# Splitting an expert's weights straight from the resident weight array instead of from a per-unit copy

### What does this kernel compute?

```python
B, S, D = 32, 128, 128          # 4096 tokens of 128 features
E, F = 8, 512                   # experts, hidden width
def ffn(x, router_w, router_b, w1, w2):
    route = softmax(x @ router_w + router_b, axis=1)
    max_prob = route.max(axis=1, keepdims=True)
    max_ind = route.argmax(axis=1)
    out = zeros_like(x)
    for e in range(E):
        a, g = split(x @ w1[e], 2, axis=1)      # w1[e]: 128 x 1024
        y = (silu(a) * g) @ w2[e]               # w2[e]: 512 x 128
        out = where((max_ind == e)[:, None], y, out)
    return out * max_prob
# x = x + attention(...);  x = x + ffn(layernorm(x))
```

### What was edited?

ScalarE and VectorE read the pair's expert number into a register of their own at the start of the step, and take the weights from `w1s` at that register's address. SyncE copies weights to `wexp` only for singles: the copies of the 15 used pairs are gone, and the first single's copy is held until the second layer of the fifteenth unit is done. Buffers and semaphores are numbered anew for singles.

```diff
@@ -214,7 +214,6 @@
         l_ctxk = [sem(f"l_ctxk{i}") for i in range(NG // 2)]
         l_ctxt = [sem(f"l_ctxt{i}") for i in range(NG // 2)]
         l_w1 = [sem(f"l_w1{i}") for i in range(NW)]
-        l_w1opt = [sem(f"l_w1opt{u}") for u in range(OPT)]
         l_w1s = sem("l_w1s")
         s_rows = sem("s_rows")
 
@@ -293,9 +292,7 @@
 
         def expert_loaded(u):
 
-            if u < OPT:
-                return l_w1opt[u], 16
-            return l_w1[(u - OPT) % NW], 16 * ((u - OPT) // NW + 1)
+            return l_w1[(u - NP) % NW], 16 * ((u - NP) // NW + 1)
 
         def rows_loaded(u):
             if u < OPT:
@@ -326,17 +323,15 @@
 
             def load_expert(u):
 
-                def split(v):
-                    sp.wait_ge(v_wlo, v + 1)
-
-                if u >= NW:
-                    if is_pair(u - NW):
-                        where_used(sp, used, u - NW, split)
-                    else:
-                        sp.wait_ge(p_gate, banks_before(u - NW + 1))
+                j = u - NP
+                if j == 0:
+                    sp.wait_ge(l_w1s, 64)
+                    sp.wait_ge(p_y, NP - NW)
+                if j >= NW:
+                    sp.wait_ge(p_gate, banks_before(u - NW + 1))
                 e = sp.value_load(unit_expert[0:1, u:u + 1], min_val=0, max_val=E - 1)
                 loaded, _ = expert_loaded(u)
-                sp.dma_start(wexp[:, u % NW, :], w1s[:, bass.ds(e * (2 * F), 2 * F)]).then_inc(loaded, 16)
+                sp.dma_start(wexp[:, j % NW, :], w1s[:, bass.ds(e * (2 * F), 2 * F)]).then_inc(loaded, 16)
 
             load_x(0)
             sp.dma_start(cst[:, 0:C_TRI], const[:, 0:C_TRI]).then_inc(l_const, 16)
@@ -374,8 +369,7 @@
                 sp.dma_start(x1_rows.rearrange("(l b) c -> l b c", b=B)[:, GB * g:GB * g + GB, :],
                              group(x1, g)).then_inc(s_rows, 16)
             used = load_units(sp)
-            sp.wait_ge(l_w1s, 64)
-            for u in range(UNITS):
+            for u in range(NP, UNITS):
                 where_used(sp, used, u, load_expert)
 
         @block.gpsimd
@@ -545,13 +539,13 @@
                 else:
                     act.activation(ht[:, odd, :], ps_ht[odd][:, 0:P], ACT.Copy).then_inc(a_ht, 1)
 
-            def weights_hi(u):
-
-                if is_pair(u):
-                    act.wait_ge(*expert_loaded(u))
-                    if u >= NH:
-                        act.wait_ge(p_gate, banks_before(u - NH + 1))
-                    act.activation(whi[:, u % NH, :], wexp[:, u % NW, :], ACT.Copy).then_inc(a_whi, 1)
+            def weights_hi(u, e):
+
+                if u <= OPT:
+                    act.wait_ge(l_w1s, 64)
+                if u >= NH:
+                    act.wait_ge(p_gate, banks_before(u - NH + 1))
+                act.activation(whi[:, u % NH, :], w1s[:, bass.ds(e * (2 * F), 2 * F)], ACT.Copy).then_inc(a_whi, 1)
 
             def silu(i):
                 def part(u):
@@ -570,12 +564,14 @@
             def step(newest):
 
                 k = newest - 2
+                if k + 2 < NP:
+                    e = act.value_load(unit_expert[0:1, k + 2:k + 3], min_val=0, max_val=E - 1)
                 where_used(act, used, k, silu(0))
                 if k < NP:
                     where_used(act, used, k, silu(1))
                 where_used(act, used, k + 1, copy_input)
                 if k + 2 < NP:
-                    weights_hi(k + 2)
+                    weights_hi(k + 2, e)
                     scale_rows(k + 2)
                 else:
                     where_used(act, used, k + 2, scale_rows)
@@ -906,13 +902,12 @@
                         dve.wait_ge(p_gate, banks_before(u - 1))
                     dve.tensor_tensor(htlo[:, odd, :], ps_ht[odd][:, 0:2 * P], hthi[:, odd, :].bitcast(F32), ALU.subtract).then_inc(v_htlo, 1)
 
-            def weights_lo(u):
-
-                if is_pair(u):
-                    dve.wait_ge(a_whi, u + 1)
-                    if u >= NH:
-                        dve.wait_ge(p_gate, banks_before(u - NH + 1))
-                    dve.tensor_tensor(wlo[:, u % NH, :], wexp[:, u % NW, :], whi[:, u % NH, :].bitcast(F32), ALU.subtract).then_inc(v_wlo, 1)
+            def weights_lo(u, e):
+
+                dve.wait_ge(a_whi, u + 1)
+                if u >= NH:
+                    dve.wait_ge(p_gate, banks_before(u - NH + 1))
+                dve.tensor_tensor(wlo[:, u % NH, :], w1s[:, bass.ds(e * (2 * F), 2 * F)], whi[:, u % NH, :].bitcast(F32), ALU.subtract).then_inc(v_wlo, 1)
 
             def result(u):
 
@@ -926,12 +921,14 @@
             def step(newest):
 
                 k = newest - 2
+                if k + 2 < NP:
+                    e = dve.value_load(unit_expert[0:1, k + 2:k + 3], min_val=0, max_val=E - 1)
                 where_used(dve, used, k - 2, result)
                 where_used(dve, used, k, gates)
                 if k + 1 < NP:
                     where_used(dve, used, k + 1, input_lo)
                 if k + 2 < NP:
-                    weights_lo(k + 2)
+                    weights_lo(k + 2, e)
 
             def no_step():
                 dve.sem_inc(v_wlo, 1)
@@ -1096,7 +1093,7 @@
                     pe.wait_ge(v_u, max(banks_before(n - 1), banks_before(NP)))
                     for ps, c0, full in ((ps_a[odd], 0, p_a), (ps_gate[odd], FC, p_gate)):
                         for c in range(FC):
-                            last = pe.matmul(ps[:, c * P:(c + 1) * P], wexp[:, n % NW, (c0 + c) * P:(c0 + c + 1) * P], ht[:, odd, :],
+                            last = pe.matmul(ps[:, c * P:(c + 1) * P], wexp[:, (n - NP) % NW, (c0 + c) * P:(c0 + c + 1) * P], ht[:, odd, :],
                                              start=True, stop=True)
                         last.then_inc(full, 1)
 
```

### What did one profiled run look like?

The page is one execution under the profiler, slowest core; times in us unless marked ns, Lnnn a source line. Parts: engine busy times, 40 slices in busy tenths (PEclk is TensorE's granted clock), DMA queues, the critical chain, the costliest instruction groups (busy, mean ns, idle before and its releaser), DMA issues.

```text
span 176.3 us, 3889 instructions
## 1 busy us (share of the span) xinstructions
PE 153.3 (87%) x1099; PEld 133.3 (76%) x1099; DVE 111.4 (63%) x372; ACT 88.3 (50%) x210; POOL 107.2 (61%) x130
## 2 busy tenths in 40 slices
PE   0896998888899599990979999999999999999980
PEld 0685897776473246630979999999999999999970
DVE  2186899988867898203567676667767777543330
ACT  2236899675510006013576776766667677333410
POOL 0335648885546000177777777777788788777633
PEclk9999999999999789879699999999999999999999
DMA  5999999953030500493445555545433344411100
GB/s 164 249 313 300 289 285 426 413 244 139 6 123 0 226 22 4 195 326 111 145 134 165 184 165 165 170 168 168 144 121 119 141 163 165 167 55 44 47 25 20
DMA packets 10059, 28.69 MB, mean 163 GB/s; under 512 B 2373, under 2 KB 2768, under 8 KB 9393
## 3 DMA queue, kind: packets, MB, share of 16 engines
q1 hardware_dynamic: 7858, 23.98, 38.3%
q0 software_dynamic: 2176, 4.40, 9.4%
HBM read 14.15 MB, written 4.39 MB: 105 GB/s over the span
## 4 chain that ended last, share of the span: by engine, by line
PE 51%; DVE 16%; issue 8%; DMA 7%; ACT 7%; SPq 4%; POOL 3%; POOLq 1%; DVEq 0%; ACTq 0%
PE banks L1112 17%; PE banks L1089 9%; PE banks L1090 8%; PE banks L1091 8%; ACT prob L493 5%; PE banks L1099 4%; DMA xs<-in_x 4%; DMA rows<-x_rows,gather_at 3%; DVE bn L650 3%; PE banks L1072 2%; DVE banks L621 2%; DVE x L655 1%; PE banks L1001 1%; DVE bn L600 1%; DVE a L860 1%
## 5 line engine op out<-in xcount | busy, mean ns | idle before, releaser
L429 POOL DMA_INDIRECT rows<-x_rows,gather_at x34 | 36.7, 1079 | 27.3 <-DVE gather_at L878 17.2
L436 POOL DMA_INDIRECT out_rows<-rows,scatter_at x34 | 39.4, 1160 | 13.2 <-issue 9.6
L1089 PE MATMUL banks<-hthi,whi 128*128 128x256 f32 x120 | 35.9, 299 | 1.9 <-DVE htlo L907 1.9
L898 DVE TENSOR_TENSOR u<-banks,sa 128x512 f32<-128x512 f32 x34 | 23.5, 691 | 20.4 <-PE banks L1091 13.7
L1090 PE MATMUL banks<-hthi,wlo 128*128 128x256 f32 x120 | 34.5, 287 | 0.0
L1091 PE MATMUL banks<-htlo,whi 128*128 128x256 f32 x120 | 34.5, 287 | 0.0
L1112 PE MATMUL banks<-w2s,u 128*128 x272 | 33.6, 275 | 0.2 <-issue 0.2
L1112 PEld LDWEIGHTS banks<-w2s,u 128*128 128x128 f32 x272 | 31.9, 192 | 0.4 <-issue 0.4
L562 ACT ACTIVATE sa<-banks 128x512 f32<-128x512 f32 x30 | 17.9, 597 | 20.3 <-DVE u L898 11.0
L915 DVE TENSOR_TENSOR wlo<-wexp,whi 128x1024 fp32r<-128x1024 f32 x15 | 18.4, 1225 | 12.6 <-ACT whi L554 7.0
L1089 PEld LDWEIGHTS banks<-hthi,whi 128*128 128x128 f32 x120 | 23.6, 197 | 2.3 <-DVE htlo L907 2.3
(11 more groups left out here) (114 smaller groups left out, 230.8 us busy)
## 6 DMA issues: line engine op xcount, KB each, us to landing
wexp<-w1s SPq DMA_DIRECT2D x19, 512.0 KB, 3.0
w1s<-in_w SPq DMA_DIRECT2D x4, 1024.0 KB, 17.3
x_rows<-x SPq DMA_DIRECT2D x8, 264.0 KB, 2.3
xs<-in_x SPq DMA_DIRECT2D x8, 256.0 KB, 7.4
w2s<-in_w SPq DMA_DIRECT2D x1, 2048.0 KB, 25.5
ctxt<-in_ctx_t SPq DMA_DIRECT2D x4, 308.0 KB, 7.1
ctxk<-in_ctx_k SPq DMA_DIRECT2D x4, 308.0 KB
rows<-x_rows,gather_at POOLq DMA_INDIRECT x34, 3.3
```

What stands on the lines that cost most here:

```text
L429: pool.indirect_dma_start(rows[:, t, :], None, x1_rows, bass.IndirectOffsetOnAxis(gather_at[:, t:t + 1], 0)).then_inc(loaded, 16)
L436: pool.indirect_dma_start(out, bass.IndirectOffsetOnAxis(scatter_at[:, t:t + 1], 0), rows[:, t, 0:D], None, bounds_check=TOKENS - 1, oob_i ...
L898: dve.tensor_tensor(rows_u[:, odd, i * F:(i + 1) * F], ps_gate[at][:, :], sa[:, at, :], ALU.mult).then_inc(v_u, 1)
L1089: pe.matmul(to, hi[:, cols], hthi[:, odd, :], start=True, stop=False)
```

### What were the times without the change?

| | before |
|---|---|
| median of 3 runs (lowest to highest) | 176.52 us (176.14 to 178.37) |
| profiled execution, its own time | 178.07 us |
| its span in the profile | 176.3 us |
| granted TensorE clock, mean | 0.97 |
| TensorE matmul busy | 153.3 us (87%) |
| VectorE busy | 111.4 us (63%) |
| GpSimd busy | 107.2 us (61%) |
| ScalarE busy | 88.3 us (50%) |
| `wexp<-w1s` copies | 19 of 512 KB, median 3.0 us to landing |

### Did it help?

Faster: a run takes 1.3% less time than it did.

| | before | after |
|---|---|---|
| median, executions taken together | 178.07 us (20) | 175.35 us (20) |
| lowest to highest | 176.14 to 181.03 us | 174.11 to 178.62 us |
| ratio after to before, 95% interval | | 0.9873 [0.9842, 0.9903] |
| span of the profiled execution | 176.3 us | 173.1 us |
| TensorE matmul busy | 153.3 us | 149.7 us |

The change makes the kernel 1.3% faster; of 178.07 us that is 2.3 us. (The medians over all 20 executions stand 2.7 us apart; the ratio leaves out those that ran slow at a lower granted clock.)

The account below looks back on a forecast made before the run. TensorE was taken to set the pace where the change acts, with GpSimd capping the gain at about 2.9 us. Gains of 2.1 and 0.4 us gave 176.5 - 2.5 = 174.0 us, range 172.8 to 176.2.

Parts of the forecast that it names:

- the steady stretch gains nothing: TensorE's full matmul row, 95 to 166 us, 4.88 us a pair: taking away the pairs' weight copies gains nothing there.
- the first pair's rows arrive 2.7 us earlier: Start of the expert layer: the first unit's gather, 5.97 us to land against a median of 3.3, lands about 2.7 us earlier.
- VectorE's own start then leaves 2.1 us of it at the first real matmul: First real matmul: starts near 82.0 instead of 84.09 us, 2.1 us earlier, after VectorE's low parts and one more register load.
- the slow clock behind it would give back 0.4 us: Stretch at granted clock 0.61: part may go with TensorE's shorter wait, 0 to 1.2 us, taken as 0.4.
- the sum for TensorE, 2.5 us: TensorE's total gain: 2.1 us at the first real matmul and 0.4 us from the slow clock.
- GpSimd caps the gain at about 2.9 us: Kernel's end: GpSimd's start does not move, so beyond about 2.9 us a faster TensorE gains nothing.
- the register loads are absorbed: New loads, some 0.5 us each, should fit ScalarE's idle 0.41 and 0.84 us before a pair's first and second SiLU.
- VectorE's 5.59 us ahead of its first low part: VectorE's first low part starts at 79.88 us, after 5.59 us put down to its own branches and loads.

### Why the time came out at the forecast while TensorE gained more than forecast

The forecast was a gain of 2.5 us, 1.4% of 176.5; measured were 1.3%. The main cause of the gain is the place of the weight copies in time. In the kernel before, four 512 KB copies shared the DMA engines with the first unit's gathers (94% busy, 341 GB/s), and the first unit's rows could be used 7.53 us after the first gather started; with the pairs' copies gone it was 4.93 us (24% busy, 55 GB/s). VectorE's two register loads just ahead of its first low part took 2.06 us beside the copies and 0.86 us without. With every copy kept and the old source of the weights, but the copies from the third on held back until rows had arrived, it was 4.46 us and the kernel took 173.81 us against 178.21 (0.9742). With the register addresses alone and all copies in their old place it stayed at 7.28 and 7.38 us in two runs, and the last scatter at 98.20 and 98.37 us after the first gather, against 98.41 before. Their times were still 0.9892 and 0.9926 of the kernel before; what they are ahead by lies in front of the first gather, in a wait for the inputs that no edit touches (5.49 us in one of them, 6.83 before, 6.29 in the changed kernel). Whether the edit has a hand in that, and so how much of the 1.3% it makes up, stays open. The Trainium skill, in "DMA: Bandwidth & Descriptors", section "Queues, rings and completion order", says that each DMA engine takes turns between the queues it has work for, a packet at a time; the traces agree as far as they show it, in that a gather issued by GpSimd is slowed by copies that SyncE issues.

Point by point:

- That the steady stretch gains nothing: right. A pair took 4.88 us before and after; the copies that are gone there left no trace on TensorE.
- That the first pair's rows arrive 2.7 us earlier: right, 7.53 - 4.93 = 2.60 us.
- That VectorE's own start then leaves 2.1 us of it at the first real matmul: right, 9.84 - 7.53 = 2.31 us. VectorE's input low part at 80.81 us comes 0.34 us after ScalarE's high part of the input is done, so VectorE and not the rows sets that matmul.
- That the slow clock behind it would give back 0.4 us: too small. The first pair ran at a granted clock of 0.61, which lies between the levels of 1.2 and 2.4 GHz, after TensorE had had nothing to do but two transposes from 79.0 to 84.1 us; now it waits from about 79.2 to 81.3 us with the transposes between, and runs at 1.00. From the first pair's first matmul to the second's it was 1.29 us less, and from the first matmul to VectorE's last result 87.43 - 86.21 = 1.22 us less. I had spread the chance of it over 0 to 1.2 us; it was all or nothing: over eight traces of these kernels the first pair took 4.29 us in the three in which TensorE had stood so for 2.0 to 2.3 us, and 5.58 to 5.79 us in the five with 3.6 to 5.1 us. One of the five is the changed kernel with four unread copies issued early: TensorE stood for 3.6 us, the clock fell to 0.69 and the later part took 87.82 us again. A profile is one execution; in how many of the changed kernel's 20 the clock held is not shown (their mean granted clocks run from 0.942 to 0.971).
- So the sum for TensorE, 2.5 us, was short by one: 2.31 + 1.22 = 3.53 us.
- That GpSimd caps the gain at about 2.9 us: right, and this is why the forecast of the time held although that sum did not. Its idle time beyond the usual 0.30 us between two, nearly all of it waits for results, fell from 3.28 to 0.44 us in total, that is 2.84 us, and its gathers and scatters lasted 0.35 us longer in all, so the last scatter starts 2.49 us earlier. That this equals the forecast's 2.5 us is luck: there 2.5 was TensorE's gain, below the cap, while the measured 2.49 is the cap less 0.35. Four more gathers, 5.0 us of work for GpSimd alone, delayed the last scatter by 3.88 us in the changed kernel and by 1.24 us in the kernel before; the difference of 2.64 us is the 2.83 us it had to spare there, less 0.14 (and some rounding) by which the gathers and scatters were lengthened differently in the two.
- That the register loads are absorbed: right in the steady stretch (idle time before the SiLU 0.41 us in both). At the start they are seen: with the register addresses alone VectorE's first low part came 0.66 us later (6.29 against 5.63), and in the changed kernel another load stands between that low part, done at 80.17 us, and the input's at 80.81, which so starts 0.34 us after ScalarE's high part is done; with copies held and the old source it was 0.03 us.
- That VectorE's 5.59 us ahead of its first low part are its own branches and loads and stay as they are: wrong, and it is why the first matmul gained 2.31 and not 2.1 us. The low part came at 5.18 us behind the first gather instead of 5.63, though it has one register load more. The trace calls that idle time issue, but it records the loads in it, and they are slower while the DMA engines are full: the two together took 2.06 us before, and 1.98 and 1.96 us with the register addresses alone; with the copies held the second fell clear of them (1.15 + 0.32 us), with four unread copies issued early too (1.18 + 0.33 us), and with the pairs' copies gone they took 0.56 + 0.30 us.

### What carries over to other kernels?

A copy that is off the critical path on its own account can still cost time through what it runs beside: ask which transfer on the path is in flight while it moves, and move or drop it there first. Holding the copies back with one wait got at least as much as taking them away (0.9742 against 0.9873; why more is not shown). Look at what is not a transfer, too: register loads of an engine that starts in that time were slowed beside the copies. And before adding up a gain on the busiest engine, find the next engine's first wait behind it: GpSimd's 2.8 us of waits near the end were the whole room for this change.

### What was not expected of the hardware?

- A gather or scatter of 128 rows holds GpSimd for 0.94 to 0.98 us, with 0.30 us between two, but 2.00 us when it starts right behind VectorE's subtraction of two SBUF inputs (a scatter from 139.33 us beside a subtraction from 139.25 us in the changed kernel), and less when it starts later into it (a gather from 90.64 us took 1.55 us beside a subtraction from 90.14 us in the kernel before). Over the changed kernel the time above the usual adds up to 10.91 us, nearly all of it from such meetings, on the engine that now sets its end. The Trainium skill, in "SBUF — State Buffer", section "Who interferes with whom", says that a VectorE instruction with two SBUF inputs contends with a GpSimd one that reads SBUF; the trace agrees, with about 1.0 us for a meeting with a subtraction of 1.23 us.
- A register load from SBUF depends on the copies beside it. VectorE's of the number of used units took 1.15 and 0.91 us with the DMA engines 94% busy, and 0.56 and 0.30 us with the pairs' copies gone. ScalarE's fifteen loads of the expert number have a median of 0.28 us in the changed kernel, and of 0.55 us in both runs with the register addresses alone and all the copies kept.
- The place of the first gather in time moved between 72.91 and 75.30 us over eight traces of kernels that do the same work up to there, while the stretch behind it was the same within 0.2 us for like kernels. A change of 1% is better read from such a mark on than from the whole time.
